# Router logits carried through the output projection, and one-turn routing of a group, in a gated cross-attention and expert layer

## The diff under test

The mean-centred router matrix (`sw_c`) is multiplied once with the folded value and output matrix (`wvo`), and its eight columns are appended to the output projection, which becomes 136 columns wide. What the input row and the bias add to a logit is made once for all 16 sequences in turn 2: `router_rows`, a copy on ScalarE, `router_back` and `router_parts` write it into eight extra columns of `x_sb`. The residual addition then yields the centred logit before scaling; `route` multiplies it by the row's inverse deviation and adds the bias. The transpose, copy, product and bias of the router per sequence are gone. Experts, ranks, exponentials and slots of a group all stand in the turn in which the group's last sequence is normalised. In the prologue the context arrives in one transfer instead of two, the queries of group 0 stand ahead of the keys of groups 1 to 3, statistics of group 2 and 3 stand earlier, and the first energies no longer wait for all keys. On GpSimd the early tiles' numbers stand ahead of the last two inverse deviations.

```diff
@@ -116,8 +116,9 @@
     ROW = 2 * D + 2
-    SCALE_AT, TOKEN_AT = 2 * D, 2 * D + 1
+    TOKEN_AT, SCALE_AT, NORM_AT, X1_AT = 0, 1, 2, 2 + D
     PER_BANK = 512 // L
     E_BANKS = 3
@@ -168,7 +169,15 @@
         wo_sb = sb("wo_sb", [P, D])
         wo_g = sb("wo_g", [P, D])
-        wvo = sb("wvo", [P, D])
+        both = sb("both", [P, 2 * D + E])
+        wvo_t, wvo = both[:, 0:D], both[:, D:2 * D + E]
+        column_mean = sb("column_mean", [P, P])
+        sw_pad = sb("sw_pad", [P, 2 * VROWS - E])
+        sw_c = sw_pad[:, VROWS - E:VROWS]
+        std1 = sb("std1", [P, B])
+        xs_t = sb("xs_t", [P, 2, P])
         bo_bc = sb("bo_bc", [P, D])
         out_bias = sb("out_bias", [P, D])
         sw_sb = sb("sw_sb", [P, E])
...
@@ -437,19 +447,18 @@
             load_x(0)
             sp.dma_start(w_small[:, :, :], w_heads).then_inc(ld_small, 16)
-            sp.dma_start(ctx_t[:, 0:J, :], ctx_in[:, 0:J, :]).then_inc(ld_ctx[0], 16)
+            sp.dma_start(ctx_t[:, :, :], ctx_in).then_inc(ld_ctx, 16)
             load_x(1)
+            sp.dma_start(sw_sb[:, :], switch_w).then_inc(ld_router, 16)
             sp.dma_start(gates[:, 0:1], g_xattn.rearrange("(a b) -> a b", a=1).broadcast_to([P, 1])).then_inc(ld_misc, 16)
             sp.dma_start(gates[:, 1:2], g_ffn.rearrange("(a b) -> a b", a=1).broadcast_to([P, 1])).then_inc(ld_misc, 16)
             sp.dma_start(wo_sb[:, :], wo_t).then_inc(ld_misc, 16)
             sp.dma_start(bo_bc[:, :], bo.rearrange("(a d) -> a d", a=1).broadcast_to([P, D])).then_inc(ld_misc, 16)
-            sp.dma_start(ctx_t[:, J:B, :], ctx_in[:, J:B, :]).then_inc(ld_ctx[1], 16)
             load_x(2)
             load_x(3)
             load_values(0)
             load_values(1)
-            sp.dma_start(sw_sb[:, :], switch_w).then_inc(ld_router, 16)
-            sp.dma_start(sbias[:, :], switch_b.rearrange("(a d) -> a d", a=1).broadcast_to([P, E])).then_inc(ld_router, 16)
+            sp.dma_start(sbias[:, :], switch_b.rearrange("(a d) -> a d", a=1).broadcast_to([P, E])).then_inc(ld_sbias, 16)
             load_values(2)
             load_values(3)
             sp.dma_start(w2_sb[:, :, :, :], w2.rearrange("e (c p) d -> p e c d", p=P)).then_inc(ld_w2, 16)
...
@@ -542,6 +553,7 @@
             build_keys(pool, 0, 0)
             first_inverse_std(1)
             build_keys(pool, 1, 1)
+            first_inverse_std(2)
             pool.iota(tile_no[:, :], pattern=[[1, TILES]], base=0, channel_multiplier=0,
                       allow_small_or_imprecise_dtypes=True).then_inc(const_done, 1)
@@ -567,6 +579,10 @@
             pool.tensor_copy(rows[:, :, TOKEN_AT].bitcast(I32), token_no[:, :]).then_inc(token_set, 1)
             pool.wait_ge(token_set, 1)
+            first_inverse_std(3)
+            pool.wait_ge(rstd1_done, G)
+            pool.tensor_tensor(std1[:, :], safe_var1[:, :], rstd1[:, :], ALU.mult).then_inc(std1_done, 1)
             def count_group(n):
                 pool.wait_ge(oh_done, n + 1)
                 for b in range(*GROUPS[n]):
...
@@ -600,8 +616,6 @@
                                    ).then_inc(rstd2_done, 1)
             def keys_ahead(b):
-                if b + 2 < G:
-                    first_inverse_std(b + 2)
                 if b + 2 < B:
                     pool.wait_ge(score_mm, b + 1)
@@ -614,17 +628,19 @@
                         pool.wait_ge(obias_done, 1)
                     pool.wait_ge(xn1_done, (b + 1) * J)
                     add_out_bias(pool, b)
+                n = group_ending(b - 3)
+                if n is not None:
+                    count_group(n)
                 if 0 <= b - 2 < B:
                     inverse_std(b - 2)
-                n = group_ending(b - 4)
-                if n is not None:
-                    count_group(n)
-                scatter_half(group_ending(b - 5), 1)
-                if b - 4 != EARLY_SEQS - 1:
+                scatter_half(group_ending(b - 4), 1)
+                if b - 3 != EARLY_SEQS - 1:
                     scatter_half(n, 0)
-            for b in range(B):
+            assert group_ending(B - 1 - 4) == group_ending(EARLY_SEQS - 1)
+            for b in range(B - 1):
                 keys_ahead(b)
             done = [0]
@@ -644,9 +660,8 @@
             for n, by in enumerate((1, 2, 4)):
                 step(pool.tensor_tensor(early_run[:, (n + 1) % 2, E // 2:], early_run[:, n % 2, E // 2:],
                                         early_run[:, n % 2, E // 2 - by:E // 2 + E - by], ALU.add))
-            inverse_std(B - 2)
             scatter_half(group_ending(EARLY_SEQS - 1), 0)
-            inverse_std(B - 1)
+            inverse_std(B - 3)
             ends = early_run[:, 1, E // 2:]
             past = early_terms[:, :, 0, :]
@@ -662,6 +677,8 @@
             step(pool.tensor_tensor(early_own[:, :], early_sums[:, :, 1], tile_no[:, 0:EARLY], ALU.add))
             pool.tensor_scalar(row0_int[:, 0:EARLY], early_own[:, :], float(P), None, ALU.mult).then_inc(early_row0, 1)
             pool.tensor_copy(expert[:, 0:EARLY], early_sums[:, :, 0]).then_inc(early_expert, 1)
+            inverse_std(B - 2)
+            inverse_std(B - 1)
             step(pool.tensor_scalar(taken[:, 1:E + 1], ends, float(EARLY), None, ALU.min))
             step(pool.tensor_tensor(used[:, :], taken[:, 1:E + 1], taken[:, 0:E], ALU.subtract))
...
@@ -720,23 +734,17 @@
             act.wait_ge(wrep_done, 1)
             first_keys(0)
             norms(0)
-            first_keys(1)
             act.wait_ge(ld_misc, 64)
             act.activation(tanhs[:, :], gates[:, :], ACT.Tanh).then_inc(tanh_done, 1)
             act.wait_ge(tanh_done, 1)
             act.activation(wo_g[:, :], wo_sb[:, :], ACT.Copy, scale=tanhs[:, 0:1]).then_inc(wog_done, 1)
             round_keys(act, 0, 0)
             queries(0)
-            first_keys(2)
-            first_keys(3)
+            for g in range(1, G):
+                first_keys(g)
             act.wait_ge(wvo_mm, 1)
-            act.activation(wvo[:, :], bank[0][:, 0:D], ACT.Copy).then_inc(wvo_done, 1)
+            act.activation(both[:, 0:2 * D], M1[:, 0:2 * D], ACT.Copy).then_inc(wvo_done, 1)
             round_keys(act, 1, 1)
-            def copy_norms(b):
-                act.wait_ge(x2t_mm, b + 1)
-                act.activation(xn2_t[:, b % 2, :], N_PLACE.get(b, M0)[:, 0:P], ACT.Copy).then_inc(x2t_done, 1)
             def copy_shift(b):
@@ -759,6 +767,10 @@
             def attention(b):
                 if b < 2:
                     norms(b + 1)
+                if b == 2:
+                    act.wait_ge(xs_mm, 1)
+                    act.activation(xs_t[:, :, :].rearrange("p n q -> p (n q)"), M0[:, 0:2 * P], ACT.Copy).then_inc(xs_copied, 1)
                 if b < B:
                     copy_shift(b)
                     if b < 2:
@@ -766,13 +778,12 @@
                     exponentials(b, 0)
                 if b == 1:
                     norms(3)
-                if 0 <= b - 3 < B:
-                    copy_norms(b - 3)
-                n = group_ending(b - 4)
+                if b < B:
+                    exponentials(b, 1)
+                n = group_ending(b - 3)
                 if n is not None:
                     route_exp(n)
                 if b < B:
-                    exponentials(b, 1)
                     exponentials(b, 2)
                 if b == 1:
                     queries(3)
@@ -786,10 +797,7 @@
             for b in range(B):
                 attention(b)
-            copy_norms(B - 3)
             route_exp(N_G - 2)
-            copy_norms(B - 2)
-            copy_norms(B - 1)
             route_exp(N_G - 1)
             for t in range(2):
                 rows_copy(t)
@@ -830,13 +838,21 @@
             wbd_k, wbd_v, wbd_q = (wbd[:, n, :, :].rearrange("p h d -> p (h d)") for n in range(3))
             def keys(g):
-                pe.wait_ge(ld_ctx[min(g, 1)], 16)
+                if g == 2:
+                    pe.wait_ge(k_done, 1)
+                if g == 3:
+                    pe.wait_ge(xt_done, 1)
                 pe.matmul(K_BANK[g][:, 0:J * L], wbd_k, ctx_t[:, g * J:g * J + J, :],
                           start=True, stop=True).then_inc(k_mm, 1)
             def norms(g):
                 pe.wait_ge(xn1_done, (g + 1) * J)
-                if g >= 1:
+                if g == 1:
+                    pe.wait_ge(obias_done, 1)
+                if g >= 2:
                     pe.wait_ge(q_done, g)
                 for j in range(J):
@@ -845,23 +861,31 @@
             def queries(g):
                 pe.wait_ge(xt_done, g + 1)
-                pe.matmul(Q_BANK[g][:, :], wbd_q, xn1_t[:, g % 2, :, :].rearrange("p j s -> p (j s)"),
+                if g == 0:
+                    pe.wait_ge(swc_done, 1)
+                pe.matmul(Q_BANK[g][:, :], wbd_q, xn1_t[:, g, :, :].rearrange("p j s -> p (j s)"),
                           start=True, stop=True).then_inc(q_mm, 1)
             pe.wait_ge(ld_small, 16)
```

(172 more changed lines are left out.)

24 lines of the change are left out of this document (10 added, 14 removed).

## The program it belongs to

```python
def _L0_xattn_ref(values, keys, query, wq, bq, wk, bk, wv, bv, wo, bo):   # 16 heads of 8
    v = values.reshape(B, Sv, HEADS, HEAD_DIM) @ wv.T + bv
    k = keys.reshape(B, Sk, HEADS, HEAD_DIM) @ wk.T + bk
    q = query.reshape(B, Sq, HEADS, HEAD_DIM) @ wq.T + bq
    energy = jnp.einsum('nqhd,nkhd->nhqk', q, k)
    attn = jax.nn.softmax(energy / jnp.sqrt(jnp.float32(D_MODEL)), axis=-1)
    out = jnp.einsum('nhqk,nkhd->nqhd', attn, v).reshape(B, Sq, D_MODEL)
    return out @ wo.T + bo

def _L0_ffn_ref(x, switch_w, switch_b, w1, b1, w2, b2):                   # 8 experts, F = 512
    t = x.reshape(-1, d)
    logits = t @ switch_w + switch_b
    route_prob = jax.nn.softmax(logits, axis=-1)
    route_prob_max = jnp.max(route_prob, axis=-1)
    routes = jnp.argmax(route_prob, axis=-1)
    out = jnp.zeros_like(t)
    for e in range(n_experts):
        h = jax.nn.gelu(t @ w1[e] + b1[e])
        y = h @ w2[e] + b2[e]
        out = jnp.where((routes == e)[:, None], y, out)
    return (out * route_prob_max[:, None]).reshape(b, s, d)

# x: 16 x 128 x 128, ctx_1024: 16 x 77 x 128, all float32
x = x + jnp.tanh(g_xattn[0]) * _L0_xattn_ref(ctx_1024, ctx_1024, _layernorm(x), ...)
x = x + jnp.tanh(g_ffn[0]) * _L0_ffn_ref(_layernorm(x), ...)
```

## Baseline

| | |
|---|---|
| measured time, median of 3 | 187.03 us (186.21 to 188.25) |
| profiled execution | 185.46 us, span 183.7 us |
| TensorE busy | 150.6 us (82%), 1877 matmuls |
| VectorE busy | 119.5 us (65%) |
| ScalarE busy | 81.1 us (44%) |
| GpSimd busy | 96.4 us (52%) |
| chain that ended last | PE 49%, DVE 22%, POOL 8%, DMA 6%, issue 6% |
| first energies of the attention | 17.38 us from the span's start |
| last rank matmuls ahead of the expert tiles | 121.98 us |
| first down projection of an expert tile | 131.39 us |

### Profiler output for the unedited kernel

One profiled execution on the slowest core, in us unless ns is written; L12 is line 12 of the kernel. 1 busy time (PEld: TensorE's weight loads), 2 busy tenths in 40 slices (PEclk: granted clock), 3 DMA queues, 4 the chain that ended last, 5 costly groups with the idle time before them and its releaser, 6 DMA issues.

```text
span 183.7 us, 5511 instructions
## 1 busy us (share of the span) xinstructions
PE 150.6 (82%) x1877; PEld 118.1 (64%) x1878; DVE 119.5 (65%) x404; ACT 81.1 (44%) x237; POOL 96.4 (52%) x185
## 2 busy tenths in 40 slices
PE   7559772999999999899999976635898999999920
PEld 2235441587777777677767765314897999999920
DVE  3704998067777897688888858667067666776420
ACT  5127542355444554564445340101864565565600
POOL 7790467018633468853788424875024545545550
PEclk9999997599999999999999999555599999999996
DMA  5299999891000001100011100118654343330000
GB/s 138 81 383 420 371 285 297 153 358 40 4 0 4 4 4 58 59 2 4 29 46 49 58 4 0 58 52 237 204 161 120 86 114 83 87 115 20 30 8 0
DMA packets 12826, 19.40 MB, mean 106 GB/s; under 512 B 2161, under 2 KB 8564, under 8 KB 12800
## 3 DMA queue, kind: packets, MB, share of 16 engines
q1 hardware_dynamic: 11296, 15.90, 28.5%
q0 software_dynamic: 1504, 3.17, 4.9%
HBM read 14.84 MB, written 4.68 MB: 106 GB/s over the span
## 4 chain that ended last, share of the span: by engine, by line
PE 49%; DVE 22%; POOL 8%; DMA 6%; issue 6%; SPq 4%; ACT 3%; DVEq 0%; POOLq 0%
PE ps_t L1076 11%; PE ps_t L1063 6%; PE ps L966 6%; PE ps_e L1063 5%; PE ps_t L896 5%; DVE shift L1171 4%; DMA ctx_t<-in_ctx_t 4%; DVE rden L1180 3%; PE ps L848 3%; POOL row_table L582 2%; DVE w_sb L1138 2%; DMA w_tile<-in_L_ffn_w 2%; PE ps_e L880 2%; PE ps L921 2%; PE ps_t L907 2%
## 5 line engine op out<-in xcount | busy, mean ns | idle before, releaser
L677 POOL DMA_INDIRECT out_rows<-res,tok x23 | 22.4, 976 | 29.1 <-DVE res L1397 28.1
L420 POOL TENSOR_TENSOR k_bd<-k_t,halfmask 128x512 f32<-128x512 f32 (+1 forms) x32 | 22.4, 722 | 25.3 <-PE ps_t L907 24.2
L750 ACT ACTIVATE probs<-ps_t 128x512 f32<-128x512 f32 (+1 forms) x48 | 23.3, 531 | 9.3 <-PE ps_t L907 9.3
L1076 PE MATMUL ps_t<-w_sb,hid 128*128 x184 | 25.1, 280 | 0.6 <-ACT hid L805 0.5
L1076 PEld LDWEIGHTS ps_t<-w_sb,hid 128*128 128x128 f32 x184 | 22.8, 195 | 1.3 <-issue 1.3
L896 PE MATMUL ps_t<-q_t,k_bd 64*128 64x128 f32 (+1 forms) x320 | 22.1, 280 | 1.5 <-ACT probs L750 1.5
L896 PEld LDWEIGHTS ps_t<-q_t,k_bd 64*128 64x128 f32 (+1 forms) x320 | 18.8, 183 | 4.5 <-issue 2.6
L582 POOL DMA_INDIRECT row_table<-rows,slot_int x16 | 16.6, 1040 | 5.7 <-issue 5.7
L1171 DVE TENSOR_REDUCE shift<-ps_e 128x12 bf16<-128x924 f32 x16 | 17.8, 1109 | 0.8 <-DMA sbias<-in_L_ffn_switch_b 0.6
L805 ACT ACTIVATE hid<-ps_e,b_sb 128x128 f32<-128x128 f32 x48 | 13.7, 367 | 7.7 <-PE ps_e L1063 7.3
L805 ACT ACTIVATE hid<-ps_t,b_sb 128x128 f32<-128x128 f32 x44 | 12.5, 367 | 9.0 <-PE ps_t L1063 8.2
(11 more groups left out here) (198 smaller groups left out, 281.7 us busy)
## 6 DMA issues: line engine op xcount, KB each, us to landing
v_cols<-in_ctx_v SPq DMA_DIRECT2D x4, 960.0 KB, 10.0
gat<-row_table SPq DMA_DIRECT2D x23, 129.0 KB, 2.1
w_sb<-in_L_ffn_w SPq DMA_DIRECT2D x1, 2048.0 KB, 9.4
w_tile<-in_L_ffn_w SPq DMA_DIRECT2D x5, 256.0 KB, 3.4
row_table<-guard SPq DMA_DIRECT2D x1, 1032.0 KB, 11.5
x_sb<-in_x SPq DMA_DIRECT2D x4, 256.0 KB, 5.4
b_bc<-in_L_ffn_b SPq DMA_DIRECT2D x1, 512.0 KB, 6.8
ctx_t<-in_ctx_t SPq DMA_DIRECT2D x1, 462.0 KB, 6.7
```

The costliest lines, as they stand in the source:

```text
L420: last = nc.gpsimd.tensor_tensor(k_bd[:, k % 2, part].rearrange("p (h l) -> p h l", h=HH), src[:, :, keys], mask[:, :, keys], ALU.mult)
L677: pool.indirect_dma_start(out=out, out_offset=bass.IndirectOffsetOnAxis(ap=tok[:, t:t + 1].bitcast(U32), axis=0), in_=res[t % RING][:, :], ...
L750: act.activation(probs[0:rows_used, b % 2, c0 * P:c1 * P], bank[3 + n][0:rows_used, 0:(c1 - c0) * P], ACT.Exp, scale=SCALE).then_inc(exp_d ...
L1076: last = pe.matmul(bank[4 + t % 2][:, 0:D], hid[:, t % 2, c, :], w2_sb[:, bass.ds(e, 1), c, :].rearrange("p a d -> p (a d)"), start=(c == ...
```

## A guess before measuring

Limits: the second context transfer in the prologue, TensorE in plain turns, VectorE from turn 10 on. Terms -1 + 1.5 - 2.5 - 1 - 2 - 4 = -9 us took 187.0 to 178.0 us, range 174.0 to 183.0.

## Timing with the edit

Run time went down by 3.6%.

The changed kernel took 180.33 us (179.24 to 181.90, 4 runs), the kernel before 187.4 us (186.21 to 188.25, 4 runs). The ratio is 0.9643, with a 95% interval of 0.9593 to 0.9693: a gain of 3.6%.

The account below looks back on a forecast made before the run.

Parts of the forecast that it names:

- Behind the attention: After the turns: last ranks lose transpose, copy and product, 2 us; ranks to first down projection 4.4 us shorter, summed as 4.
- The early loads: Early tiles: slots of sequences 10 and 11 come 5 us earlier, numbers precede the last two deviations; rows and weights ready.
- The group turns: From turn 10 on: pairs of about 6.2 and 4.4 us replace 5.35 each; 0.3 us a pair, 1 us in all.
- the forecast's other premise: Turns from 10 on: VectorE sets their 5.35 us and keeps nearly the same work, gaining about 0.3 us a pair.
- Plain turns: Attention turns bound by TensorE at 4.95 us: each loses about 0.6 us of queue; five give some 2.5 us.
- The one-off work of turn 2: Turn 2: router rows, their copy, products and three VectorE steps cost an estimated 1.5 us.
- The prologue: Before the turns: one earlier context transfer in place of two brings the first energies perhaps 1 us forward.
- The strongest way to the other side: Group turns: ranks, slots, scatters in series, late keys, over 1 us wait in each of eight; 189.5 us; slower chance 0.04.

## Afterwards

### Why the prediction was right in sum, and which steps missed

The kernel went from 187.4 to 180.3 us. The forecast was 178.0 us (174.0 to 183.0), a gain of 9 us; 7 came. The main cause was named rightly: the time fell behind the attention, where the first expert tiles no longer wait for their rows and weights. In a trace of each kernel, the stretch from turn 15 to the last down projection fell from 70.4 to 62.3 us. When only the early tiles' loads were held until the last ranks, the changed kernel took 185.7 us, and its gain of 3.6% shrank to 1.1%; that hold starts the loads 1.8 us later against the ranks than the kernel before did, so it gives an upper bound.

Three kernels tell which parts of the change paid, each as a ratio to the kernel before. With only the early tiles' numbers put ahead of the last two inverse deviations on GpSimd it was 0.983 (0.976 to 0.989). With that order, the new logits and the new prologue, but a group's routing over two turns, it was 0.963 (0.958 to 0.968). With the merged turns as well, which is the whole change, it was 0.964 (0.959 to 0.969). So the order brought about half of the gain, the logits with the prologue the other half, and the merging nothing that the runs show.

- **Behind the attention, forecast -6 us; measured -8.1 us between two traces.** The last ranks stood 12.4 us behind turn 15 instead of 16.0: 3.6 us, where 2 were forecast from a transpose, a copy and a product. Those 2 us were right, and the rest is two terms that the forecast left out. With the new order on GpSimd the ranks came after 17.1 us with the old logits and after 15.0 with the new ones, 2.1 us less; the order had cost 1.2 us, and merging gave 2.6. From the last ranks to the first down projection it took 6.3 us where about 5 were forecast, against 9.5 and 10.1 in two traces of the kernel before, and to the fourth 12.4 us instead of 18.4 (16.1 in the other trace). The tiles that follow gave up to 1.5 us back (37.5 us from the fourth to the last, against 36.0 and 37.0). TensorE's granted clock between 120 and 133 us was 0.50 in the kernel before and 0.75 with the change, so work at a higher clock is part of that gain; no run parts the two.
- **The early loads: both reasons given for them hold, and one of them was paid for.** The forecast named the slots of sequences 10 and 11 a turn (5 us) earlier, and the early numbers ahead of the last two inverse deviations on GpSimd. Counted from turn 15, the first early load began after 15.6 us in the kernel before, after 12.7 with the order on GpSimd alone, after 12.2 with the new logits too, and after 7.8 with the merged turns. So the order is worth 2.8 us and the merging 4.4. But merging made the turns from 3 to 15 longer by 3.2 us (57.25 against 60.48), which is most of it: by the clock of the span the first load began at 117.0 us with the whole change and at 117.1 us with the routing over two turns. The order cost nothing in the turns: put alone into the kernel before, it moved the load from 121.5 (122.1 in its second trace) to 118.8 us, and 3.2 us were gained.
- **The group turns, forecast -1 us beside plain partners of 4.4 us: this step failed.** From turn 6 to turn 15 the kernel before took 47.6 us and the changed one 47.6 (46.9 in the trace with the loads held). A turn with a whole group's routing took 5.2 to 6.0 us, by the 6.2 of the forecast; but the turn behind it took 4.8 to 5.1 (5.8 once, where TensorE's granted clock was 0.71), and not 4.4. There two scatters of 1.0 to 1.3 us stand ahead of the next keys on GpSimd, and with them moved away one such turn took 4.3 us. With the routing over two turns, and the new logits kept, turns 6 to 15 took 44.4 us. That answers the forecast's other premise, that VectorE sets these turns and keeps nearly the same work, so that they gain 1 us in all: the new logits are worth some 3 us in group turns too, and merging spent them. A part of the 3 us is moved behind turn 15, where one group's slots then stand.
- **Plain turns, forecast 0.6 us each: right in size, but fewer than counted.** They fell from 4.95 to 4.29 us. The forecast counted five and put them at 2.5 us, where five times 0.6 is 3.0; the kernel before has four turns of 4.95 us, three ahead of turn 6 and one between turns 9 and 10, which gave 2.6 us.
- **The one-off work of turn 2, forecast +1.5 us: too small by more than half.** Without it the ratio to the kernel before was 0.944 instead of 0.964, which is 3.7 us; a part of that may be a higher granted clock in that kernel (0.83 between 27 and 37 us, against 0.50 to 0.70). The forecast is hardly more than what TensorE needs for the router rows and their transpose (1.3 us), and leaves little for the round trip: VectorE waited 2.44 us for the products to come back, and the projection of sequence 0 then 0.94 us for VectorE's three steps.
- **The prologue, forecast perhaps -1 us: between nothing and 1 us came.** In the one trace of the changed kernel the first energies began at 17.55 us. Four kernels that share its prologue began them at 15.5 to 16.4 us, and three traces with the old prologue at 17.38, 17.34 and 16.37. By the transpose of turn 0 little of it was left (19.2 to 21.2 us in the five, 20.2 to 20.4 in the three). Two things in the rows can have cost it, and no run tried either by itself: TensorE's product with the late router matrix, at 7.96 us, stood ahead of all keys, and the norms of group 1 moved behind the output bias on VectorE, from 15.6 to 18.0 us.
- **The strongest way to the other side**, merged turns with scatters ahead of the keys, was real: it cost some 3 us in the turns. It did not decide, because the earlier loads and last ranks gave the time back.

Moving scatters behind the keys made the kernel slower (ratio 0.977). One step of VectorE that subtracts one row tile from another, 0.18 us elsewhere, took 1.72 us while GpSimd was busy almost without a break. The Trainium skill (SBUF — State Buffer, section "Who interferes with whom") says that a VectorE instruction with two inputs in SBUF contends with a GpSimd instruction that reads SBUF, and that the order of issue decides which of the two blocks. The trace agrees in that the stretched step has two such inputs, and the reduction just ahead of it, with one input, took its usual 0.17 us. It also ended at 92.99 us, just behind GpSimd's first instruction of the keys (91.89 to 92.94), which reads two tiles. But the step had begun at 91.27, ahead of that instruction and during a scatter, so by the order of issue it is not the one to block on the keys. It was seen in one execution, and no run isolated it: the cause stays open.

### What to carry to other kernels

When a stage is bound by a chain over several engines, look first at the order of work on the engine that is not busy: one move of two small steps on GpSimd was worth half of what the whole change brought. Merging small steps into one turn moves a peak onto an engine whose next duty, here the keys, stands behind it; count the turn behind the peak as well. Measure a stage from the end of the one ahead of it, and not only from the start of the span: loads that began at the same time in two kernels stood 4.4 us apart against the end of the attention. Work done once to shorten a loop has to be priced as a round trip in series, engine by engine, and set where the engines wait anyway.

### What the runs showed of the hardware that was not expected

- A load of 4 KB behind 1 MB of others in SyncE's queue was as late as a large one: 5.25 us from its issue to its landing, and the 616 KB of the context took 5.1.
- TensorE's granted clock was 0.50, the lower of its two levels (1.2 GHz of 2.4), between 120 and 133 us in the kernel before, where it waited for loads between tiles: eight matmuls of an up projection took 2.05 us there and 1.06 us later. Where two executions of one kernel differed most, at the first tiles, this was the stretch.
- VectorE's subtraction of 128x16 numbers took 1.72 us in place of 0.18 beside GpSimd's scatter and keys, in one execution.
